# One 16-sequence decoder kernel: decay in PSUM, the C product shared with GpSimd, and the experts' weight matmul on 128 rows

## The chip, the cores and the metric

The kernel runs on one core of a Trainium2 chip. The metric is the device time of one execution in microseconds; lower is better. Engines are called by their names: TensorE (PE in the profile, its weight load PEld), VectorE (DVE), ScalarE (ACT), GpSimd (POOL), SyncE (SP).

## What is computed

The reference is a small decoder of two layers over x of 16 sequences x 128 steps x 256 channels, with a context of the same shape. Six blocks follow each other, each normed and added to x: attention with 4-bit weights, a WKV recurrence, a ternary feed-forward, a selective state space (S6), a long convolution, and a mixture of 16 experts (top 4) with a shared expert. The change touches the state space and the experts. Their core in the reference:

```python
def step(h, inp):                       # S6, n = 16 states, d = 256 channels
    delta_t, B_t, C_t, x_t = inp
    dA = jnp.exp(delta_t[..., None] * A)
    h = h * dA + (delta_t * x_t)[..., None] * B_t[:, None, :]
    y_t = jnp.einsum('bdn,bn->bd', h, C_t)
    return (h, y_t)
...
out = jax.nn.relu(y @ out_proj_weight.T + out_proj_bias)
out = out + D * hidden_states
```

```python
g = jnp.einsum('th,ehi->tei', x, w_gate)      # experts: e = 16, i = 176
u = jnp.einsum('th,ehi->tei', x, w_up)
a = jax.nn.silu(g) * u
a = a * combine[:, :, None]                   # the weight of expert e for token t
y = jnp.einsum('tei,eih->th', a, w_down)
y = y + jax.nn.silu(x @ sw_gate) * (x @ sw_up) @ sw_down
```

## The kernel before

Channels lie on the 128 partitions in CH = 2 halves; the free dimension is time, in NG = 4 groups of GB = 4 sequences, GT = 512 columns a group. The stages run one after the other.

**State-space loop (stage_s6, second block).** A unit k is one group g and one state n: 4 x 16 = 64 units (UNITS). Each engine has its own instruction stream; semaphores order them. In a unit:

- TensorE spreads row n of B over 128 partitions into one of two b banks (`spread`, L1309: a one-hot row `eye` of 64 rows, heads and rests of B and C, against `parts`), four units ahead, and row n of C into one of two c banks, one unit ahead. It then adds the product `hc` into y_bank by an identity matmul (`sum_states`, L1315; float32, so each of the 2 halves is 2 passes). After n = 1 of the next group it projects y with the output weight (`project`, L1324, eight passes into the two banks of o_bank).
- ScalarE copies the b bank to SBUF (`keep_b`, L1360) and makes the decay exp(delta * A) for both halves (L1368) into a ring of 4 in SBUF. At n = 2 it copies y_bank (`keep_y`, L1348), at n = 6 it applies the ReLU (L1354).
- GpSimd multiplies dx by the b row to give u (L1390, 128 x 1024, ring of 4).
- VectorE scans h = h * decay + u over all 1024 columns (L1416; both inputs in SBUF, the first column of each sequence has decay 0), then multiplies h by the c bank into hc, ring of 2 (L1423). After n = 8 it finishes the last group: y = x * D + r (`finish`, L1405).

**Experts (stage_experts, last block).** Hidden units of all experts and the shared one are laid side by side and cut into 5 blocks of 5 tiles. For each block, 4 groups x 5 tiles give 20 units, 100 in all. In a unit TensorE makes six matmuls for gate (L1781 to L1783: head x head, rest x head, head x rest for both channel halves), six for value, one that spreads the experts' weight over the tile's 128 rows (L1813: `pick`, 64 rows, against `parts`, 64 rows), and six for the down projection of the unit two before. ScalarE applies SiLU (L1835), VectorE multiplies by value (L1896) and by weight (L1901), ScalarE and GpSimd split the result into head and rest (L1828, L1857) and split the next block's weights (L1624, L1629). In front of the loop, GpSimd's stream holds only the 16 rests of block 0 (L1629).

## Time and profile before

| | |
|---|---|
| median of 3 runs | 1864.18 us (1859.58 to 1866.79) |
| the profiled execution | 1867.5 us, its span 1865.7 us |
| TensorE busy | 1436.9 us, 77% |
| VectorE busy | 1110.8 us, 60% |
| GpSimd busy | 806.4 us, 43% |
| ScalarE busy | 697.7 us, 37% |
| state-space loop, 889 to 1186 us | 297 us |
| experts' loop, about 1377 to 1850 us | 100 units |

How to read it: the span runs from the first to the last instruction of the profiled execution. A busy share is an average over stages with different limits, so each stage is read by itself: which engine has no idle time in it, and what ends the idle time of the others. TensorE's granted clock is given as a share of full speed; its two levels are 1.2 and 2.4 GHz (0.50 and 1.00), and a value between is a mean over time. Line numbers are those of the kernel before. In rows of the timeline the start of each instruction is exact to 0.01 us, and matmul durations include the pipeline, so distances between starts tell the pace.

### The profile page before, as it was taken

Reading aid. Unit: us, or ns where it says so; the run is one execution under the profiler, and the core shown is the slowest. Engines: PE = TensorE matmul, PEld = TensorE weight load, DVE = VectorE, ACT = ScalarE, POOL = GpSimd, SP = SyncE. Lnnn points to the kernel's source line nnn. Section 1 sums busy time; section 2 is a strip of 40 time slices with the busy share of each in tenths; the row PEclk is TensorE's granted clock in tenths of the full one; section 3 lists DMA queues with packets and bytes.
Section 4 is the critical chain, followed back from the end, with each engine's and each line's share of the span. In section 5 each row is a group of like instructions: output and inputs, shape, how many; then the busy total and the mean of one; then the engine's idle time right before and its main releaser. Section 6 shows DMA issues by size and latency. Waiting matters only on the chain. (4 is left out here: it accounts for less than half of the span.)

```text
span 1865.7 us, 21025 instructions
## 1 busy us (share of the span) xinstructions
PE 1436.9 (77%) x6771; PEld 1049.7 (56%) x6772; DVE 1110.8 (60%) x1517; ACT 697.7 (37%) x1527; POOL 806.4 (43%) x610
## 2 busy tenths in 40 slices
PE   3999999999982232057786877684379999999997
PEld 3888888888872110043222222374247777777775
DVE  5444444444437787984899999769843333333333
ACT  3344444444433247645544443132143232222221
POOL 2332333233113233901998877569234343434321
PEclk8999999999985566587788888787579999999999
DMA  6212011100000200000000000100110101010001
GB/s 190 59 46 46 21 26 45 45 0 0 0 0 1 82 0 1 0 13 0 0 0 0 0 0 1 46 1 0 47 46 1 46 1 46 1 46 0 0 0 45
DMA packets 38214, 42.15 MB, mean 23 GB/s; under 512 B 4880, under 2 KB 34496, under 8 KB 38016
## 3 DMA queue, kind: packets, MB, share of 16 engines
q1 hardware_dynamic: 38144, 41.30, 7.9%
q8 instruction: 34, 0.56, 0.1%
q14 instruction: 36, 0.29, 0.1%
HBM read 39.19 MB, written 2.10 MB: 22 GB/s over the span
## 5 line engine op out<-in xcount | busy, mean ns | idle before, releaser
L1390 POOL TENSOR_TENSOR s_u<-s_dx,s_b_rows 128x1024 f32<-128x1024 f32 x64 | 249.7, 3930 | 36.8 <-ACT s_b_rows L1360 29.0
L1857 POOL TENSOR_TENSOR moe_hidden_rest<-moe_hidden,moe_hidden_head 128x512 fp32r<-128x512 f32 x100 | 128.2, 1282 | 305.4 <-ACT moe_hidden_head L1828 305.4
L1896 DVE TENSOR_TENSOR moe_scaled<-moe_silu,moe_value_bank 128x512 f32<-128x512 f32 x100 | 68.7, 687 | 291.4 <-PE moe_value_bank L1783 291.4
L360 POOL TENSOR_TENSOR attn_probs<-attn_probs,attn_inverse_sums 128x512 f32<-128x512 f32 x64 | 66.7, 1042 | 351.9 <-DVE attn_inverse_sums L514 351.9
L1315 PE MATMUL s_y_bank<-s_hc,all_ident 128*128 128x512 f32 x256 | 162.9, 770 | 71.1 <-DVE s_hc L1423 71.0
L1416 DVE TENSOR_TENSOR_SCAN s_h<-s_decay,s_u 128x1024 f32<-128x1024 f32 x64 | 200.2, 3129 | 5.5 <-ACT s_decay L1368 4.5
L1835 ACT ACTIVATE moe_silu<-moe_gate_bank 128x512 f32<-128x512 f32 x100 | 59.8, 598 | 335.5 <-PE moe_gate_bank L1783 335.5
L1315 PEld LDWEIGHTS s_y_bank<-s_hc,all_ident 128*128 128x128 f32 x256 | 51.9, 225 | 141.4 <-DVE s_hc L1423 94.1
L558 ACT ACTIVATE attn_probs<-attn_s_bank,attn_neg_max 128x128 f32<-128x128 f32 x256 | 90.6, 366 | 66.6 <-DVE attn_neg_max L507 66.6
L531 ACT ACTIVATE attn_probs_turned<-attn_t_bank 128x512 f32<-128x512 f32 x64 | 38.2, 597 | 164.3 <-PE attn_t_bank L398 164.3
L500 DVE TENSOR_SCALAR attn_keys<-attn_k_bank,attn_bk 128x512 f32<-128x512 f32 x64 | 48.0, 750 | 73.2 <-PE attn_k_bank L379 73.2
L1781 PE MATMUL moe_y_bank<-moe_hidden_head,moe_weight_head 128*128 128x512 f32 x200 | 88.4, 442 | 0.9 <-POOL moe_hidden_rest L1857 0.9
L1360 ACT ACTIVATE s_b_rows<-s_b_bank 128x512 f32<-128x512 f32 x64 | 38.1, 596 | 134.9 <-PE s_b_bank L1309 134.9
L1368 ACT ACTIVATE s_decay<-s_delta,s_a 128x508 f32<-128x508 f32 x128 | 84.6, 711 | 10.3 <-DVE s_h L1416 10.3
L507 DVE TENSOR_REDUCE attn_neg_max<-attn_s_bank 128x4 f32<-128x512 f32 x64 | 44.3, 692 | 65.1 <-PE attn_s_bank L444 63.4
L421 PE MATMUL attn_v_bank<-attn_weight_head,attn_xh 128*128 128x256 f32 x256 | 78.3, 306 | 5.7 <-PEq L69 5.7
L1031 PE MATMUL ffn_turn_bank<-all_identb,ffn_q 128*128 128x128 bf16 x128 | 11.2, 237 | 92.8 <-DVE ffn_q L978 92.8
L1423 DVE TENSOR_TENSOR s_hc<-s_h,s_c_bank 128x1024 f32<-128x1024 f32 x64 | 78.1, 1220 | 5.9 <-issue 3.8
L1781 PE MATMUL moe_gate_bank<-moe_xh,moe_weight_head 128*128 128x512 f32 x200 | 79.1, 395 | 1.9 <-PEq L1640 1.8
L1783 PE MATMUL moe_gate_bank<-moe_xl,moe_weight_head 128*128 128x512 f32 x200 | 78.3, 392 | 0.0
L1782 PE MATMUL moe_gate_bank<-moe_xh,moe_weight_rest 128*128 128x512 f32 x200 | 78.3, 392 | 0.0
L1781 PE MATMUL moe_value_bank<-moe_xh,moe_weight_head 128*128 128x512 f32 x200 | 78.1, 390 | 0.0
(303 smaller groups left out, 4111.3 us busy)
## 6 DMA issues: line engine op xcount, KB each, us to landing
moe_raw<-in_moe_gate SPq DMA_DIRECT2D x5, 640.0 KB, 4.2
moe_raw<-in_moe_value SPq DMA_DIRECT2D x5, 640.0 KB, 5.4
moe_raw<-in_moe_down SPq DMA_DIRECT2D x5, 640.0 KB, 7.3
all_x<-in_x SPq DMA_DIRECT2D x4, 512.0 KB, 5.5
all_y<-in_ctx SPq DMA_DIRECT2D x1, 2048.0 KB, 13.0
attn_codes<-in_L_attn_wq_codes SPq DMA_DIRECT2D x8, 256.0 KB, 2.5
attn_scales<-in_L_attn_wq_scales SPq DMA_DIRECT2D x32, 64.0 KB, 3.5
attn_codes<-in_L_attn_wk_codes SPq DMA_DIRECT2D x8, 256.0 KB, 4.1
```

Source lines behind the costliest of these rows:

```text
L421: nc.tensor.matmul(v_bank[:, k * PW:(k + 1) * PW], XH[:, c, b, :], WH[:, w, 4 + c, :], start=c == 0, stop=False)
L558: last = nc.scalar.activation(PR[:, j, b, :], s_bank[:, b * T:(b + 1) * T], ACT.Exp, bias=NM[:, j, b:b + 1], accum_out=SM[:, j, b:b + 1])
L1315: last = nc.tensor.matmul(y_bank[:, c, :], ident[:, :], hc[:, n % 2, c, :], start=n == 0, stop=n == STATES - 1)
L1368: last = nc.scalar.activation(decay[:, k % RING, c, :].rearrange("p (b t) -> p b t", b=GB)[:, :, 1:T], delta[:, c, GB * g:GB * g + GB, 1:T ...
L1390: nc.gpsimd.tensor_tensor(u[:, n % RING, :, :].rearrange("p c (b t) -> p c b t", b=GB), dx[:, :, bass.ds(g * GB, GB), :], b_rows[:, n % (2 ...
L1416: nc.vector.tensor_tensor_scan(h[:, n % 2, :, :].rearrange("p c t -> p (c t)"), decay[:, n % RING, :, :].rearrange("p c t -> p (c t)"), u[ ...
L1423: nc.vector.tensor_tensor(hc[:, n % 2, :, :], h[:, n % 2, :, :], c_bank[n % 2][:, :].unsqueeze(1).to_broadcast([P, CH, GT]), ALU.mult).the ...
L1781: nc.tensor.matmul(out, a_head, b_head, start=first, stop=False)
L1782: nc.tensor.matmul(out, a_rest, b_head, start=False, stop=False)
L1783: return nc.tensor.matmul(out, a_head, b_rest, start=False, stop=last)
L1857: nc.gpsimd.tensor_tensor(HL[:, r, :], hidden[:, r, :], HH[:, r, :].bitcast(F32), ALU.subtract).then_inc(hl_made, 1)
L1896: nc.vector.tensor_tensor(scaled[:, r, :], silu[:, r, :], value_bank[r][:, :], ALU.mult).then_inc(scaled_made, 1)
```

## The change

In the state-space loop:

- decay moves from an SBUF ring of 4 to two PSUM tiles of two banks each. To free the banks, the b spread and the c spread have one bank each (before two), and the projection has no bank of its own: it goes through the b bank in two halves, one after n = 3 and one after n = 5 (PROJECT), each with its ReLU in the next unit; b spreads wait until that ReLU has read the bank (`outs_before`).
- ScalarE makes the decay one unit ahead (`forget(k + 1)`), then, in odd units, copies the c bank to SBUF (`keep_c`), then copies b four units ahead; keep_y moves to n = 0.
- in odd units VectorE multiplies only the first channel half by C, and waits until keep_c has read the bank; GpSimd multiplies the second half from the SBUF copy (`weigh`, 128 x 512), after making u two units ahead. In even units VectorE multiplies both halves as before. TensorE's sum waits for GpSimd's half in odd units.
- the first columns of decay are cleared by two VectorE memsets instead of one by GpSimd; finish is behind n = 9.

In the experts: `pick` and `parts` have 128 rows; rows 64 to 127 are set to zero once by two GpSimd memsets at the start of the stage, and the weight matmul contracts over 128 rows. TensorE waits for the memsets once in front of its loop.

```diff
-        RING = 4
         UNITS = NG * STATES
-        decay, u = (s.sb(n, [P, RING, CH, GT]) for n in ("decay", "u"))
+        U_RING, ROWS, AHEAD = 4, 8, 4
+        u = s.sb("u", [P, U_RING, CH, GT])
...
-        b_rows = s.sb("b_rows", [P, 2 * RING, GT])
-        AHEAD = 3
+        b_rows, c_rows = s.sb("b_rows", [P, ROWS, GT]), s.sb("c_rows", [P, 2, GT])
         y, r = s.sb("y", [P, CH, GT]), s.sb("r", [P, CH, GT])
...
-        b_bank = [s.ps(f"b_bank{k}", [P, GT]) for k in range(2)]
-        c_bank = [s.ps(f"c_bank{k}", [P, GT]) for k in range(2)]
-        y_bank, o_bank = s.ps("y_bank", [P, CH, GT]), s.ps("o_bank", [P, CH, GT])
...
+        decay = [s.ps(f"decay{k}", [P, CH, GT]) for k in range(2)]
+        b_bank, c_bank, y_bank = s.ps("b_bank", [P, GT]), s.ps("c_bank", [P, GT]), s.ps("y_bank", [P, CH, GT])
+        PROJECT = (3, 5)
...
+                def spread_b(k, now):
...
+                    wait(pe, b_kept, k)
+                    wait(pe, o_kept, outs_before(now))
+                    nc.tensor.matmul(b_bank[:, :], eye[:, n:n + 1].to_broadcast([2 * BC, P]),
+                                     parts[:, g * GT:(g + 1) * GT], start=True, stop=True).then_inc(b_made, 1)
+                def spread_c(k):
+                    g, n = k // STATES, k % STATES
+                    wait(pe, weighed0, k)
+                    wait(pe, c_kept, k // 2)
+                    nc.tensor.matmul(c_bank[:, :], eye[:, STATES + n:STATES + n + 1].to_broadcast([2 * BC, P]),
+                                     parts[:, g * GT:(g + 1) * GT], start=True, stop=True).then_inc(c_made, 1)
...
+                    pe.wait_ge(weighed0, k + 1)
                     for c in range(CH):
-                        last = nc.tensor.matmul(y_bank[:, c, :], ident[:, :], hc[:, n % 2, c, :],
+                        if c and shared(k):
+                            pe.wait_ge(weighed1, k // 2 + 1)
+                        last = nc.tensor.matmul(y_bank[:, c, :], ident[:, :], hc[:, k % 2, c, :],
                                                 start=n == 0, stop=n == STATES - 1)
                     last.then_inc(y_made, 1)
...
+                def project(g, e, spread):
...
-                    wait(pe, o_kept, g)
-                    for e in range(CH):
-                        for c in range(CH):
-                            last = nc.tensor.matmul(o_bank[:, e, :], WOT[:, c, e * P:(e + 1) * P], y[:, c, :],
-                                                    start=c == 0, stop=c == CH - 1)
+                    pe.wait_ge(b_kept, spread)
+                    wait(pe, o_kept, CH * g + e)
+                    for c in range(CH):
+                        last = nc.tensor.matmul(b_bank[:, :], WOT[:, c, e * P:(e + 1) * P], y[:, c, :],
+                                                start=c == 0, stop=c == CH - 1)
                     last.then_inc(o_made, 1)
...
+                for k in range(AHEAD):
+                    spread_b(k, 0)
+                spread_c(0)
+                for k in range(UNITS):
+                    g, n = k // STATES, k % STATES
+                    if k + AHEAD < UNITS:
+                        spread_b(k + AHEAD, k)
+                    if k + 1 < UNITS:
+                        spread_c(k + 1)
+                    if n == 0:
+                        wait(pe, y_kept, g)
+                    sum_states(n, k)
+                    if g and n in PROJECT:
+                        project(g - 1, PROJECT.index(n), min(k + AHEAD + 1, UNITS))
+                for e in range(CH):
+                    project(NG - 1, e, UNITS)
...
+                def relu(g, e):
...
+                    act.wait_ge(o_made, CH * g + e + 1)
+                    nc.scalar.activation(r[:, e, :], b_bank[:, :], ACT.Relu, bias=ob[:, e:e + 1]).then_inc(o_kept, 1)
...
+                    wait(act, u_made, k - ROWS + 1)
+                    nc.scalar.activation(b_rows[:, k % ROWS, :], b_bank[:, :], ACT.Copy).then_inc(b_kept, 1)
+                def keep_c(k):
+                    act.wait_ge(c_made, k + 1)
+                    wait(act, weighed1, k // 2 - 1)
+                    nc.scalar.activation(c_rows[:, k // 2 % 2, :], c_bank[:, :], ACT.Copy).then_inc(c_kept, 1)
+                def forget(k):
+                    g, n = k // STATES, k % STATES
+                    wait(act, scanned, k - 1)
+                    for c in range(CH):
+                        last = nc.scalar.activation(
+                            decay[k % 2][:, c, :].rearrange("p (b t) -> p b t", b=GB)[:, :, 1:T],
+                            delta[:, c, GB * g:GB * g + GB, 1:T], ACT.Exp, scale=A[:, c, n:n + 1])
+                    last.then_inc(decayed, 1)
+                act.wait_ge(cleared, 2)
+                forget(0)
+                for k in range(AHEAD):
+                    keep_b(k)
...
+                    if k + 1 < UNITS:
+                        forget(k + 1)
+                    if shared(k):
+                        keep_c(k)
+                    if g and n - 1 in PROJECT:
+                        relu(g - 1, PROJECT.index(n - 1))
+                    if k + AHEAD < UNITS:
+                        keep_b(k + AHEAD)
+                    if g and n == 0:
                         keep_y(g - 1)
...
+                    g = k // STATES
+                    wait(pool, scanned, k - U_RING + 1)
+                    pool.wait_ge(b_kept, k + 1)
+                    nc.gpsimd.tensor_tensor(
+                        u[:, k % U_RING, :, :].rearrange("p c (b t) -> p c b t", b=GB),
+                        dx[:, :, GB * g:GB * g + GB, :],
+                        b_rows[:, k % ROWS, :].rearrange("p (b t) -> p b t", b=GB).unsqueeze(1)
+                        .to_broadcast([P, CH, GB, T]), ALU.mult).then_inc(u_made, 1)
+                def weigh(k):
+                    pool.wait_ge(scanned, k + 1)
+                    pool.wait_ge(c_kept, k // 2 + 1)
+                    wait(pool, y_made, k - 1)
+                    nc.gpsimd.tensor_tensor(hc[:, k % 2, 1, :], h[:, k % 2, 1, :], c_rows[:, k // 2 % 2, :],
+                                            ALU.mult).then_inc(weighed1, 1)
...
+                for k in range(UNITS):
+                    if k + 2 < UNITS:
+                        make_u(k + 2)
+                    if shared(k):
+                        weigh(k)
...
+                    g, n = k // STATES, k % STATES
+                    dve.wait_ge(decayed, k + 1)
+                    dve.wait_ge(u_made, k + 1)
+                    wait(dve, weighed0, k - 1)
+                    wait(dve, weighed1, k // 2 if shared(k) else 0)
+                    nc.vector.tensor_tensor_scan(
+                        h[:, k % 2, :, :].rearrange("p c t -> p (c t)"),
+                        decay[k % 2][:, :, :].rearrange("p c t -> p (c t)"),
+                        u[:, k % U_RING, :, :].rearrange("p c t -> p (c t)"), 0.0, ALU.mult, ALU.add).then_inc(scanned, 1)
+                    dve.wait_ge(scanned, k + 1)
+                    dve.wait_ge(c_made, k + 1)
+                    wait(dve, c_kept, k // 2 + 1 if shared(k) else 0)
+                    wait(dve, y_made, k - 1)
+                    own = 1 if shared(k) else CH
+                    nc.vector.tensor_tensor(hc[:, k % 2, 0:own, :], h[:, k % 2, 0:own, :],
+                                            c_bank[:, :].unsqueeze(1).to_broadcast([P, own, GT]),
+                                            ALU.mult).then_inc(weighed0, 1)
+                    if n == 9 and g:
+                        finish(g - 1)
...
-        pick = s.sb("pick", [2 * ROWS, 2, BH], F32R)
-        parts = s.sb("combine_parts", [2 * ROWS, NB * T], F32R)
-        weights_in, rows_in, rows_set, head_set, rest_set = (
-            s.sem(n) for n in ("weights_in", "rows_in", "rows_set", "head_set", "rest_set"))
+        pick = s.sb("pick", [P, 2, BH], F32R)
+        parts = s.sb("combine_parts", [P, NB * T], F32R)
...
+            nc.scalar.activation(pick[0:2 * ROWS, w, :], raw_rows[:, :], ACT.Copy).then_inc(rows_set, 1)
...
+                nc.gpsimd.memset(pick[2 * ROWS:P, :, :].bitcast(F32), 0.0).then_inc(blanked, 1)
+                nc.gpsimd.memset(parts[2 * ROWS:P, :].bitcast(F32), 0.0).then_inc(blanked, 1)
+                pool.wait_ge(blanked, 2)
...
+                pe.wait_ge(blanked, 2)
```

## Rows read from the trace of the kernel before

**Rows 1.** The head of the view of instruction groups: the span

```profile
core 0 of [0], span 1865.7 us
```

**Rows 2.** Stretches: start:end, us, busy of PE, PEld, DVE, ACT, POOL, PEclk, DMA

```profile
889.00:1186.00 297.00, 223.04 (x406) 79.19 (x406) 285.89 (x134) 123.88 (x201) 249.65 (x64) 0.82 0.00 0
...
969.00:977.00 8.00, 6.39 (x16) 2.75 (x16) 7.93 (x5) 2.78 (x6) 8.00 (x3) 1.00 0.00 0
...
1400.00:1500.00 100.00, 99.96 (x404) 73.78 (x403) 33.74 (x46) 29.84 (x62) 38.22 (x38) 1.00 0.07 22
```

**Rows 3.** Groups by line: out<-in xcount | busy us, mean ns | idle before, releasers

```profile
L1390 POOL TENSOR_TENSOR s_u<-s_dx,s_b_rows 128x1024 f32<-128x1024 f32 x64 | 249.7, 3930 | 36.8 <-ACT s_b_rows L1360 29.0 <-DVE s_h L1416 7.9
L1416 DVE TENSOR_TENSOR_SCAN s_h<-s_decay,s_u 128x1024 f32<-128x1024 f32 x64 | 200.2, 3129 | 5.5 <-ACT s_decay L1368 4.5 <-POOL s_u L1390 1.0
...
L1368 ACT ACTIVATE s_decay<-s_delta,s_a 128x508 f32<-128x508 f32 x128 | 84.6, 711 | 10.3 <-DVE s_h L1416 10.3
L1423 DVE TENSOR_TENSOR s_hc<-s_h,s_c_bank 128x1024 f32<-128x1024 f32 x64 | 78.1, 1220 | 5.9 <-issue 3.8
...
L1360 ACT ACTIVATE s_b_rows<-s_b_bank 128x512 f32<-128x512 f32 x64 | 38.1, 596 | 134.9 <-PE s_b_bank L1309 134.9
```

**Rows 4.** Timeline of VectorE: start, us, engine, line; two scans mid-loop, two late

```profile
992.14 3.12 DVE L1416 TENSOR_TENSOR_SCAN s_h<-s_decay,s_u 128x1024 f32<-128x1024 f32 x1
...
996.44 3.12 DVE L1416 TENSOR_TENSOR_SCAN s_h<-s_decay,s_u 128x1024 f32<-128x1024 f32 x1
...
1177.44 2.28 DVE L1416 TENSOR_TENSOR_SCAN s_h<-s_decay,s_u 128x1024 f32<-128x1024 f32 x1
...
1180.89 2.28 DVE L1416 TENSOR_TENSOR_SCAN s_h<-s_decay,s_u 128x1024 f32<-128x1024 f32 x1
```

**Rows 5.** Views of single lines: duration ns min/median/max; the last a group row

```profile
L1390 POOL TENSOR_TENSOR s_u<-s_dx,s_b_rows x64: 2346/4338/4356, 889.0 to 1169.8; 128x1024 f32<-128x1024 f32 x64
...
L360 POOL TENSOR_TENSOR attn_probs<-attn_probs,attn_inverse_sums x64: 1040/1042/1045, 52.9 to 547.4; 128x512 f32<-128x512 f32 x64
...
L1896 DVE TENSOR_TENSOR moe_scaled<-moe_silu,moe_value_bank 128x512 f32<-128x512 f32 x100 | 68.7, 687 | 291.4 <-PE moe_value_bank L1783 291.4
```

**Rows 6.** Timeline behind n = 1: projection, b spread, its copy, the next b

```profile
972.56 3.60 PE L1324 MATMUL s_o_bank<-s_y,s_out_proj_turned 128*128 128x512 f32 x8
...
976.09 0.50 PE L1309 MATMUL s_b_bank<-s_bc_parts,s_eye 64*128 64x512 f32 x1
...
976.62 0.60 ACT L1360 ACTIVATE s_b_rows<-s_b_bank 128x512 f32<-128x512 f32 x1 [5.22 <-PE s_b_bank L1309]
...
978.66 0.50 PE L1309 MATMUL s_b_bank<-s_bc_parts,s_eye 64*128 64x512 f32 x1
```

**Rows 7.** Timeline of TensorE at half clock: b spread, state sum, next b spread

```profile
930.42 0.79 PE L1309 MATMUL s_b_bank<-s_bc_parts,s_eye 64*128 64x512 f32 x1
...
931.99 3.73 PE L1315 MATMUL s_y_bank<-s_hc,all_ident 128*128 128x512 f32 x4 [0.35 <-DVE s_hc L1423]
...
935.65 0.50 PE L1309 MATMUL s_b_bank<-s_bc_parts,s_eye 64*128 64x512 f32 x1
```

**Rows 8.** Timeline of VectorE: the finish of a group, both halves merged

```profile
1000.74 4.30 DVE L1405 SCALAR_TENSOR_TENSOR all_y<-s_xt,s_skip,s_r 128x512 f32<-128x512 f32 x2
```

**Rows 9.** Timeline of TensorE in the experts' loop around the weight matmul

```profile
1504.56 0.19 PEld L1783 LDWEIGHTS moe_value_bank<-moe_xl,moe_weight_head 128*128 128x128 f32 x1
1504.78 0.39 PE L1783 MATMUL moe_value_bank<-moe_xl,moe_weight_head 128*128 128x512 f32 x1
...
1505.10 0.18 PEld L1813 LDWEIGHTS moe_weight_bank<-moe_combine_parts,moe_pick 64*128 64x128 f32 x1 [0.35 <-issue]
...
1505.53 0.50 PE L1781 MATMUL moe_y_bank<-moe_hidden_head,moe_weight_head 128*128 128x512 f32 x1
...
1505.86 0.39 PE L1782 MATMUL moe_y_bank<-moe_hidden_head,moe_weight_rest 128*128 128x512 f32 x1
...
1509.81 0.18 PEld L1813 LDWEIGHTS moe_weight_bank<-moe_combine_parts,moe_pick 64*128 64x128 f32 x1 [0.35 <-issue]
```

103 lines of the change are left out of this document (23 added, 80 removed).

## The prediction, made before the changed kernel was run

> **What bounds the kernel now.** I looked first at the span [rows 1], then at stretches of it, because the change touches only two of the stages. In the view of stretches the state-space loop holds 297 us of the span, and there VectorE is busy 285.9 us of 297 at a mean clock of 0.82 for TensorE, so VectorE sets its pace; in the experts' stretch TensorE is busy 99.96 of 100 us at clock 1.00, so TensorE does [rows 2]. The groups of the first loop then show how VectorE fills its time: 64 scans of 3.13 us and 64 products of 1.22 us, with 5.5 and 5.9 us of idle time before them; GpSimd's 64 products for u take 3.93 us each on the mean [rows 3]. In order of time one unit lasts 4.30 us (992.14 to 996.44). But the last scans of the loop take only 2.28 us, and their unit 3.45 us (1177.44 to 1180.89) [rows 4]. What differs there is that GpSimd has run out of work. GpSimd's own instruction has the same two faces: 2.35 us at the least, 4.34 us in the median [rows 5]. A scan with both inputs in SBUF and GpSimd's product get in each other's way: scan and u would need 2.28 + 2.35 us alone and both end 0.85 and 1.99 us later. The product with C (one input in PSUM) shows none of this: mean 1.22 us [rows 3] while GpSimd works through nearly all of the loop.
>
> **The change, part by part: the state-space loop.** (1) Decay goes to PSUM, so the scan has one SBUF input. No row has a scan with an input in PSUM. Its ends are 2.28 us (no conflict) and 3.13 us (nothing gained); I take 2.28, because the VectorE product that reads PSUM costs the same 1.22 us beside a working GpSimd throughout. u then goes to 2.35 us. (2) The C product of an odd unit is halved on VectorE: 512 columns took 0.69 us [rows 5], against 1.22. An even unit is then 3.45 us as in [rows 4]; an odd one is 0.53 us shorter, 2.92 us. A pair costs 6.37 us where it cost 8.60. Over 32 pairs: 203.8 against 275.2 us, **-71.4 us**.
>
> Who must keep that pace? GpSimd: two u and one half product a pair. The half product (both inputs SBUF, 512 columns) lies between 1.04 us, the row of the softmax product of that size [rows 5], and half of a hindered u, 2.17; I take 1.04 to 1.2, as nothing hinders it. That is 2 x 2.35 + 1.2 = 5.9 us of 6.37: covered, with 0.5 us left. GpSimd's wait for scan k stands in front of u(k+3), which VectorE wants only three scans later, and TensorE's sum of unit k waits for the half product with the next b and c spreads behind it; it is done about 1.2 us after the scan, 0.1 us before the second half of the sum comes up: nothing. TensorE at full clock: from one b spread to the next 2.57 us (976.09 to 978.66) [rows 6], of 3.19: covered. ScalarE: two exponentials of 0.71, a copy of b at 0.60 [rows 3], and in odd units a copy of c, priced the same: 2.3 us a unit on the mean, covered in sum, but now in a chain. The new wait is VectorE's odd product on keep_c: the exponentials for k+1, then keep_c(k), stand behind keep_b(k+3), which follows TensorE's state sum of unit k-2. Counting from the even product's start at 0: b is spread at 0.07, kept from 0.6 (0.53 behind its matmul [rows 6]), exponentials 1.1 to 2.4, keep_c until 2.95; the product is due at 3.45. Slack 0.5 us at full clock, none at half clock. Writing the exponentials to PSUM has no row; up to 0.25 us more for each would still fit, and less is possible, but ends nothing.
>
> (3) The output projection now shares the one b bank. It runs in halves behind n=3 and n=5, and the next b spread waits for its ReLU. From the end of product n=3 (0): c spread and sum until 2.3; four matmul passes at 0.44 (eight took 3.53, 972.56 to 976.09 [rows 6]) until 4.05; ReLU, priced like the 0.60 copy, until 4.75; b 0.53 to 5.3; keep_b to 5.9; exponentials to 7.2; keep_c to 7.85. The product of n=5 was due at 3.45 + 2.31 = 5.76: VectorE stands 2.05 us. Behind n=5 the same holds for n=7. 2 x 3 groups x 2.05 = **+12.3 us**. Before, two b banks and separate output banks hid all of this. Its ends: 0 (if ScalarE's order leaves room) and 6 x 4 us at half clock.
> (4) The copy of y stands in front of the exponentials at n=0 and keeps c of n=1 late by about 0.9 us: 3 x 0.9 = **+2.7 us**.
> (5) The clock. TensorE stayed at clock 1.00 while busy 6.39 of 8 us [rows 2], which is the share of 2.57 in 3.19; with less to do between sum and product it fell again and again, hence the 0.82 of the loop. At half clock its unit is long: sum to next b 3.66 us, and 5.23 from b to b with one wait within [rows 7]. Such a unit costs up to 2 us. The pauses of each group (the finish, and the project waits) will let it fall; I take six such units, **+12 us**. Ends: 0, and the 0.36 of the time that clock 0.82 means.
> (6) The finish of a group has two SBUF inputs as before and costs its 4.30 us [rows 8] in both. Start (four b spreads one behind the other through one bank) and tail (project, ReLU, project, ReLU instead of both overlapped): **+2 us**, between 0 and 4. The two VectorE memsets of decay's first columns and the wait of ScalarE on them lie in front of GpSimd's first u of 2.35 us: nothing.
> Sum for this loop: -71.4 + 12.3 + 2.7 + 12 + 2 = -42.4 us.
>
> **The change, part by part: the experts' weight.** One unit takes 4.71 us (1505.10 to 1509.81). Of the 19 steps from matmul to matmul in it three are long: 1504.78 to 1505.10 into the 64-row matmul (0.32), 1505.10 to 1505.53 behind it (0.43), and 1505.53 to 1505.86 (0.33) [rows 9]. Together 1.08; the other 16 take 3.63, or 0.227 each, so three ordinary steps would be 0.68: 0.40 us lost. The row on the weight load shows why I put this down to the 64 rows: a 128-row load starts 0.22 us ahead of its matmul, under the one before; the 64-row load starts only with its own matmul, behind 0.35 us of "issue". The waits in the code are no cause: between the gate and value products there is one as well, and no gap. With 128 rows each step should be 0.227: 100 units x 0.40 = **-40 us**, all on the path since TensorE is the bound. Ends: 0 and -43 (19 x 0.227 exactly, and the faster restarts). The other engines keep 4.31 us: VectorE has 1.4 us a unit, ScalarE and GpSimd about 2. The two GpSimd memsets ahead of it stand before weights' rests that wait for ScalarE in any case, and `blanked` is reached long before TensorE's first product: nothing. Without that cover they would cost some 2 us once.
> Here a rule speaks against the change. The Trainium skill ("TensorE: Matmul & The Clock Gate", Part 3) says that a weight load overlaps running matmuls only where its row group differs, and that a matmul of few rows takes as long as one of 128. By it, 64 rows should be the case that overlaps and 128 the one that doesn't, and padding would bring 0 instead of -40. The trace doesn't bear the first half out: every 128-row load in [rows 9] overlaps.
>
> **The sum.** 1867.5 us (profiled execution; its span is 1865.7 [rows 1]) - 42.4 - 40 = 1785.1. The median of the runs is 3.3 us below the profiled one, so **1782 us**.
>
> **The rivals.** A, *the padding brings nothing*: the three gaps come from something else around this matmul. For it: I have no 128-row version of it. Against: the load's own row. Time 1782 + 40 = 1822. B, *the clock stays at 0.82*: 36% of the time at half clock gives 1 / (0.36/5.2 + 0.64/3.19) = 3.71 us a unit, 237 us, a gain of 38; less the 17 us of (3), (4) and (6), less 40: 1803. For it: the pauses in every group; against: clock 1.00 at this load. C, *slower*: the conflict stays although decay lies in PSUM (the scan still takes what GpSimd needs). Then u stays at 4.34 and GpSimd, with the half product on top, becomes the bound: (2 x 4.34 + 1.6) / 2 = 5.15 us a unit against 4.30, +54 us, less 40: 1879. It decides from the point where a unit takes 4.93 us (64 x 0.63 = 40). Against it: the 1.22 us of the C product. The Trainium skill ("SBUF — State Buffer", Who interferes with whom) sides against C too: only a VectorE instruction with two SBUF inputs, or in a two-port mode, contends with GpSimd. No run here has shown it for a scan. D, *better*: (3) to (5) are nearly hidden: 1782 - 25 = 1757.
>
> **How the numbers follow.** Forecast 0.62, A 0.11, B 0.15, C 0.05, D 0.07. The range 1756 to 1815 holds the forecast with the bounds of its terms, B and D; A and C stay out. This kernel's time can be told from no change at about 0.5% (1855 to 1873): faster 0.93, same 0.02, slower 0.05.
>
> **What would show it.** Scan rows at 2.28 us and u at 2.35 us prove (1); 3.1 and 4.3 prove C. Unit lengths of 3.45 and 2.92 us, gaps of about 2 us before the C product of n=5 and n=7, released by ScalarE's copy of c, show (3). The granted clock of the loop tells forecast from B: above 0.9 against 0.82. In the experts a unit of 4.31 us, no "issue" idle before L1813's weight load; 4.71 us is A. I would be wrong most easily in (3) and (5), where short chains over four engines are priced, and if a scan reading PSUM is slow by itself.

## The result, and the profile of the changed kernel

The changed kernel takes 1776.66 us (median of 4 runs, 1773.62 to 1788.48); the kernel before took 1861.88 us beside it (4 runs, 1858.85 to 1866.79). The ratio is 0.9536, with a 95% interval of 0.949 to 0.9582: 4.6% faster. The forecast was 1782 us, 5 us above the median, and its range held. The scan and the weight matmul changed as forecast. The terms of the sum need a closer look, because they missed in both directions and partly cancel, and the runs below found a gain that is given back.

The profiled execution of the changed kernel took 1776.74 us, its span is 1775.0 us. The view of groups by line, in the stretch 889 to 1135 us, answers to [rows 3] (out<-in, count | busy us, mean ns | idle time before them in us, and what ended it). GpSimd's half product L1432 and the copy of c L1385 are new:

```profile
L1422 POOL TENSOR_TENSOR s_u<-s_dx,s_b_rows 128x1024 f32<-128x1024 f32 x64 | 152.1, 2395 | 4.8 <-ACT s_b_rows L1380 4.8
L1464 DVE TENSOR_TENSOR_SCAN s_h<-s_decay,s_u 128x1024 f32<-128x1024 f32 x64 | 146.1, 2282 | 5.9 <-POOL s_u L1422 5.5 <-ACT s_decay L1391 0.3
...
L1391 ACT ACTIVATE s_decay<-s_delta,s_a 128x508 f32<-128x508 f32 x128 | 82.4, 681 | 8.6 <-DVE s_h L1464 8.6
L1473 DVE TENSOR_TENSOR s_hc<-s_h,s_c_bank 128x1024 f32<-128x1024 f32 x64 | 61.1, 954 | 24.5 <-ACT s_c_rows L1385 21.8 <-PE s_c_bank L1327 1.0
...
L1432 POOL TENSOR_TENSOR s_hc<-s_h,s_c_rows 128x512 f32<-128x512 f32 x32 | 40.7, 1271 | 50.3 <-DVE s_h L1464 26.5 <-issue 17.3 <-ACT s_c_rows L1385 6.5
```

The scan fell from 3.13 to 2.28 us on the mean, u from 3.93 to 2.40 us. The price stands in the fourth row: the C product now waits 21.8 us in all for the copy of c. VectorE in order of time shows the pair of units (start, us, engine, line), where [rows 4] showed 4.30 us a unit:

```profile
908.70 2.28 DVE L1464 TENSOR_TENSOR_SCAN s_h<-s_decay,s_u 128x1024 f32<-128x1024 f32 x1
911.01 1.22 DVE L1473 TENSOR_TENSOR s_hc<-s_h,s_c_bank 128x1024 f32<-128x1024 f32 x1
912.15 2.28 DVE L1464 TENSOR_TENSOR_SCAN s_h<-s_decay,s_u 128x1024 f32<-128x1024 f32 x1
914.47 0.69 DVE L1473 TENSOR_TENSOR s_hc<-s_h,s_c_bank 128x512 f32<-128x512 f32 x1
915.07 2.28 DVE L1464 TENSOR_TENSOR_SCAN s_h<-s_decay,s_u 128x1024 f32<-128x1024 f32 x1
```

Even unit 3.45 us, odd unit 2.92 us. The stretches (busy us of PE, PEld, DVE, ACT, POOL, then the granted clock) answer to [rows 2]: 0.94 where the loop had 0.82.

```profile
889.00:1135.00 246.00, 199.90 (x408) 74.07 (x407) 214.09 (x134) 139.06 (x234) 191.60 (x96) 0.94 0.00 0
905.00:955.00 50.00, 43.76 (x94) 16.21 (x94) 47.91 (x31) 32.78 (x56) 45.12 (x24) 1.00 0.00 1
985.00:1005.00 20.00, 14.81 (x23) 5.11 (x22) 15.90 (x11) 8.22 (x15) 12.08 (x6) 0.74 0.00 1
```

And TensorE in the experts' loop, beside [rows 9]: the weight load now starts under the matmul before it, with no idle time, and from one weight matmul to the next is 4.31 us (1500.24 to 1504.55) where it was 4.71:

```profile
1500.02 0.39 PE L1835 MATMUL moe_value_bank<-moe_xl,moe_weight_head 128*128 128x512 f32 x1
1500.02 0.19 PEld L1865 LDWEIGHTS moe_weight_bank<-moe_combine_parts,moe_pick 128*128 128x128 f32 x1
1500.24 0.39 PE L1865 MATMUL moe_weight_bank<-moe_combine_parts,moe_pick 128*128 128x512 f32 x1
...
1500.47 0.39 PE L1833 MATMUL moe_y_bank<-moe_hidden_head,moe_weight_head 128*128 128x512 f32 x1
...
1504.55 0.39 PE L1865 MATMUL moe_weight_bank<-moe_combine_parts,moe_pick 128*128 128x512 f32 x1
```

**Where the time went.** From the first scan to the start of the last finish the loop took 301.1 us before (891.64 to 1192.74) and takes 247.9 us now (894.33 to 1142.27), 53.2 less. The weight matmuls, first to last, took 464.6 us before (1380.4 to 1845.0) and take 426.7 now (1329.1 to 1755.8), 37.9 less. Together that is 91.1 us, against 90.8 between the two profiled executions (1867.5 and 1776.74).

### The profile page after: what moved, and what is told of

The parts are those of the page before. It is cut to its first block and busy times, and to the rows that moved or that the text cites. A ratio compares the mean times of both kernels' runs of the same rounds, so it can differ in the third digit from the quotient of the medians.

```text
span 1775.0 us, 21324 instructions
## 1 busy us (share of the span) xinstructions
PE 1366.7 (77%) x6772; PEld 1047.9 (59%) x6772; DVE 1038.9 (59%) x1519; ACT 712.3 (40%) x1559; POOL 751.6 (42%) x643
## 5 line engine op out<-in xcount | busy, mean ns | idle before, releaser
L1422 POOL TENSOR_TENSOR s_u<-s_dx,s_b_rows 128x1024 f32<-128x1024 f32 x64 | 152.1, 2395 | 4.8 <-ACT s_b_rows L1380 4.8
L1464 DVE TENSOR_TENSOR_SCAN s_h<-s_decay,s_u 128x1024 f32<-128x1024 f32 x64 | 146.1, 2282 | 5.9 <-POOL s_u L1422 5.5
L1335 PE MATMUL s_y_bank<-s_hc,all_ident 128*128 128x512 f32 x256 | 135.1, 652 | 2.0 <-ACT s_y L1370 1.5
L1833 PE MATMUL moe_y_bank<-moe_hidden_head,moe_weight_head 128*128 128x512 f32 x200 | 77.9, 389 | 0.8 <-POOL moe_hidden_rest L1909 0.8
L1835 PE MATMUL moe_value_bank<-moe_xl,moe_weight_head 128*128 128x512 f32 x200 | 78.3, 391 | 0.0
L1834 PE MATMUL moe_value_bank<-moe_xh,moe_weight_rest 128*128 128x512 f32 x200 | 78.3, 391 | 0.0
L1335 PEld LDWEIGHTS s_y_bank<-s_hc,all_ident 128*128 128x128 f32 x256 | 45.8, 199 | 54.3 <-issue 50.0
```

Source lines behind the costliest of these rows:

```text
L1335: last = nc.tensor.matmul(y_bank[:, c, :], ident[:, :], hc[:, k % 2, c, :], start=n == 0, stop=n == STATES - 1)
L1422: nc.gpsimd.tensor_tensor(u[:, k % U_RING, :, :].rearrange("p c (b t) -> p c b t", b=GB), dx[:, :, GB * g:GB * g + GB, :], b_rows[:, k % R ...
L1464: nc.vector.tensor_tensor_scan(h[:, k % 2, :, :].rearrange("p c t -> p (c t)"), decay[k % 2][:, :, :].rearrange("p c t -> p (c t)"), u[:, ...
L1833: nc.tensor.matmul(out, a_head, b_head, start=first, stop=False)
L1834: nc.tensor.matmul(out, a_rest, b_head, start=False, stop=False)
L1835: return nc.tensor.matmul(out, a_head, b_rest, start=False, stop=last)
```

## The experiments

Two things could be tested by doing one part alone: where the scan's gain comes from, and what the padding is worth. Then came the sharing of the C product and the waits of the new order. Line numbers in rows are those of the run's own kernel, a few off the changed kernel's. "The loop" is always the distance from the first scan to the start of the last finish in the profiled execution. In three kernels that have the same state-space loop (the changed one and the two with fewer rows in the experts) it is 247.9, 247.7 and 247.9 us, so a difference of 1 us in it can be read. The intervals of the times are wider: where two versions lie less than about 10 us apart, they touch or overlap, and the size of the effect is read from the loop.

### Decay back in SBUF

```diff
-        decay = [s.ps(f"decay{k}", [P, CH, GT]) for k in range(2)]
+        decay = [s.sb(f"decay{k}", [P, CH, GT]) for k in range(2)]
```

> The changed kernel with one line different: the two decay tiles lie in SBUF, all else (order, half product on GpSimd, one b bank) stays. Theory (scan with two SBUF inputs and GpSimd's products hinder each other): scans back at about 3.1 us, u at 4 us or more; a pair of units has 4.56 us of scan and 4.2 us of GpSimd work that meet, plus 1.75 us that don't, together about 9.8 us, so 4.9 us a unit against 3.19, the loop some 90 to 110 us longer, about 1870 us in all. Rival (the gain came from the shorter VectorE work and the new order, not from where decay lies): scan stays near 2.3 us and the time within 10 us of 1777.

Measured: 1861.57 us (1854.22 to 1878.14), ratio to before 0.9999 (0.9969 to 1.0028). That is the time of before: the experts keep their gain, and the loop takes 334.3 us, 33 more than before and 86 more than in the changed kernel (expected were 90 to 110, and 1870 us in all). The views of the single lines (ns min/median/max), then VectorE and GpSimd over one pair, from their timelines:

```profile
L1422 POOL TENSOR_TENSOR s_u<-s_dx,s_b_rows x64: 2333/4333/4351, 890.0 to 1203.8; 128x1024 f32<-128x1024 f32 x64
L1432 POOL TENSOR_TENSOR s_hc<-s_h,s_c_rows x32: 1257/3245/3262, 903.2 to 1215.0; 128x512 f32<-128x512 f32 x32
L1464 DVE TENSOR_TENSOR_SCAN s_h<-s_decay,s_u x64: 2291/3142/4436, 892.4 to 1211.5; 128x1024 f32<-128x1024 f32 x64
```

```profile
935.89 2.34 POOL L1422 TENSOR_TENSOR s_u<-s_dx,s_b_rows 128x1024 f32<-128x1024 f32 x1
936.06 4.32 DVE L1464 TENSOR_TENSOR_SCAN s_h<-s_decay,s_u 128x1024 f32<-128x1024 f32 x1
938.19 4.34 POOL L1422 TENSOR_TENSOR s_u<-s_dx,s_b_rows 128x1024 f32<-128x1024 f32 x1
941.13 0.69 DVE L1473 TENSOR_TENSOR s_hc<-s_h,s_c_bank 128x512 f32<-128x512 f32 x1 [0.75 <-ACT s_c_rows L1385]
941.73 2.95 DVE L1464 TENSOR_TENSOR_SCAN s_h<-s_decay,s_u 128x1024 f32<-128x1024 f32 x1
942.50 3.25 POOL L1432 TENSOR_TENSOR s_hc<-s_h,s_c_rows 128x512 f32<-128x512 f32 x1
944.71 1.22 DVE L1473 TENSOR_TENSOR s_hc<-s_h,s_c_bank 128x1024 f32<-128x1024 f32 x1
945.87 4.32 DVE L1464 TENSOR_TENSOR_SCAN s_h<-s_decay,s_u 128x1024 f32<-128x1024 f32 x1
```

A pair takes 9.81 us with decay in SBUF, where it takes 6.37 with decay in PSUM. Scan, u and half product all get longer in the median, and nothing else was touched. So the memory that the scan reads decay from is what makes the loop fast; sharing the C product without it makes a pair longer than the 8.60 us of the kernel before. GpSimd, with the half product on top, is busy 309.5 us of the 331 us from 889 to 1220, as rival C had it. The Trainium skill ("SBUF — State Buffer", Who interferes with whom) says that a VectorE instruction with at most one SBUF input, outside the two-port modes, does not contend with GpSimd; for this scan the runs agree.

The rows also show how the two hinder each other: they take turns. The u that starts first (935.89) takes its usual 2.34 us. The scan that starts under it takes 4.32 us: from that u's end (938.23) its own 2.28 us reach to 940.51, and it ended at 940.38. The next u starts under the scan and takes 4.34 us: from the scan's end 2.35 us reach to 942.73, and it ended at 942.53. The half product stands under the next scan in the same way: 944.68 and 1.27 make 945.95, it ended at 945.75. So whichever starts second stands still until the first has ended, and the profile counts that in its duration, not as idle time. The kernel before did the same; its GpSimd rows beside the scan of 996.44 [rows 4], which ended at 999.56:

```profile
993.08 4.33 POOL L1390 TENSOR_TENSOR s_u<-s_dx,s_b_rows 128x1024 f32<-128x1024 f32 x1
...
997.37 4.35 POOL L1390 TENSOR_TENSOR s_u<-s_dx,s_b_rows 128x1024 f32<-128x1024 f32 x1
```

Over both loops this rule gives the end of 276 of the 288 scans, u's and half products to within 0.21 us; of the other twelve, ten stand beside a finish and two started 0.01 us apart. The 0.85 and 1.99 us of the prediction are these waits, not a slower pace.

### The padding alone

The kernel before with the experts' part of the change and nothing else (the diff is the last part of the one shown ahead of the prediction).

> The kernel before with only the experts' part of the change (pick and parts on 128 rows, the two memsets, one wait of TensorE). Theory: experts' unit 4.71 to 4.31 us, 100 units, 1862 to about 1823 us, and no other stage moves. Rival A of the prediction (the gaps are not from the 64 rows): 1862 us. If the two parts of the change help each other, this one alone gives clearly less than 38 us.

Measured: 1822.83 us (1817.94 to 1826.92), ratio 0.9779 (0.9751 to 0.9808), 42 us below the 1864.73 us of the kernel before beside it. From the first weight matmul to the last it is 426.5 us where it was 464.6, 38 us less. In its trace the weight loads start at 1502.16, 1506.46 and 1510.77 us, 4.30 and 4.31 apart. Rival A (padding brings nothing) falls, and the state-space loop keeps its 301.0 us: the two parts of the change neither help nor hinder each other.

### How many rows it takes

The prediction put the gap down to "the 64 rows". Is that a matter of missing rows, or of a limit? Pick and parts of the experts on 96 rows, and later on 72:

```diff
-        pick = s.sb("pick", [P, 2, BH], F32R)
-        parts = s.sb("combine_parts", [P, NB * T], F32R)
+        USED = 3 * ROWS                  # second run: 2 * ROWS + 8
+        pick = s.sb("pick", [USED, 2, BH], F32R)
+        parts = s.sb("combine_parts", [USED, NB * T], F32R)
...
-                nc.gpsimd.memset(pick[2 * ROWS:P, :, :].bitcast(F32), 0.0).then_inc(blanked, 1)
-                nc.gpsimd.memset(parts[2 * ROWS:P, :].bitcast(F32), 0.0).then_inc(blanked, 1)
+                nc.gpsimd.memset(pick[2 * ROWS:USED, :, :].bitcast(F32), 0.0).then_inc(blanked, 1)
+                nc.gpsimd.memset(parts[2 * ROWS:USED, :].bitcast(F32), 0.0).then_inc(blanked, 1)
```

> The changed kernel with pick and parts of the experts on 96 rows instead of 128. Theory (any matmul whose row count differs from its neighbours' can't load its weights under the one before): the same three gaps as with 64 rows, 0.40 us a unit, experts' unit 4.71 us: 1777 + 38 = about 1815. Rival 1 (the loss grows with the rows that are missing): half of it, about 1796. Rival 2 (only 64 rows or fewer are slow): 1777.

Measured: 1780.57 us (1775.54 to 1795.22), ratio 0.957 (0.9497 to 0.9643): my theory of any row count below 128 was wrong, rival 2 (only 64 rows or fewer are slow) right. For 72 rows the expectation was:

> The changed kernel with the experts' pick and parts on 72 rows (64 that hold data, 8 of zeros) instead of 128; the result is the same. Theory after the run with 96 rows: what loses 0.40 us a unit is a switch between a matmul of 64 rows or fewer and one of more, so 72 rows cost nothing: each weight load starts about 0.22 us ahead of its matmul, a unit takes 4.31 to 4.33 us, the time is 1777 to 1781 us. Rival: the loss grows with the rows that are missing (none at 96 or more, some at 72): then there is idle time in front of the weight load again, a unit takes up to 4.71 us, and the time is between 1785 and 1817 us.

Measured: 1778.01 us (1775.18 to 1794.21), ratio 0.9559 (0.9483 to 0.9634). TensorE's timeline, with 96 rows and then with 72:

```profile
1502.81 0.39 PE L1836 MATMUL moe_value_bank<-moe_xl,moe_weight_head 128*128 128x512 f32 x1
1502.82 0.19 PEld L1866 LDWEIGHTS moe_weight_bank<-moe_combine_parts,moe_pick 96*128 96x128 f32 x1
1503.04 0.40 PE L1866 MATMUL moe_weight_bank<-moe_combine_parts,moe_pick 96*128 96x512 f32 x1
```

```profile
1503.79 0.39 PE L1836 MATMUL moe_value_bank<-moe_xl,moe_weight_head 128*128 128x512 f32 x1
1503.79 0.19 PEld L1866 LDWEIGHTS moe_weight_bank<-moe_combine_parts,moe_pick 72*128 72x128 f32 x1
1504.01 0.40 PE L1866 MATMUL moe_weight_bank<-moe_combine_parts,moe_pick 72*128 72x512 f32 x1
```

Both load ahead, and a unit takes 4.33 us in both (1502.82 to 1507.15, 1503.79 to 1508.12), 0.02 more than with 128. So eight more rows are enough, and rows left empty are not what costs. Is it the 64 rows as such, or the change between row counts? The state-space loop of the changed kernel answers, where two 64-row spreads follow each other and a 128-row sum follows them:

```profile
965.46 0.18 PEld L1319 LDWEIGHTS s_b_bank<-s_bc_parts,s_eye 64*128 64x128 f32 x1 [1.67 <-issue]
965.49 0.47 PE L1319 MATMUL s_b_bank<-s_bc_parts,s_eye 64*128 64x512 f32 x1 [0.87 <-ACT s_r L1375]
965.58 0.18 PEld L1327 LDWEIGHTS s_c_bank<-s_bc_parts,s_eye 64*128 64x128 f32 x1
965.80 0.39 PE L1327 MATMUL s_c_bank<-s_bc_parts,s_eye 64*128 64x512 f32 x1
...
966.12 0.30 PEld L1335 LDWEIGHTS s_y_bank<-s_hc,all_ident 128*128 128x128 f32 x2 [0.35 <-issue]
```

The second 64-row load (965.58) starts 0.22 us ahead of its matmul, under the 64-row matmul before it; the 128-row load behind it has the 0.35 us of "issue" that the 64-row load has between 128-row matmuls [rows 9]. So the 0.40 us is the price of changing from more than 64 rows to 64 and back. The Trainium skill ("TensorEngine Tiling (Array Packing)", Key Properties) says that changing the tiling mode drains the engine, and lists (Available Configurations) a mode of 64 rows beside the one of 128; that rule fits these rows, though no run here shows the mode itself. The rule weighed in the prediction ("TensorE: Matmul & The Clock Gate", Part 3, also of the Trainium skill), by which padding should have brought nothing, doesn't fit: it brought 38 us in the experts' loop. The prediction took one sentence of that part; the same part also names loads into a background weight buffer as ones that overlap.

### Without sharing the C product

```diff
         def shared(k):
-            return k % 2 == 1
+            return False
...
-                    wait(pe, c_kept, k // 2)
```

> The changed kernel without the shared C product: VectorE multiplies both halves in every unit, no copy of c, no half product on GpSimd. Decay stays in PSUM. Every unit is then 3.45 us: 64 x 3.45 = 220.8 against 203.8 us, +17 by itself. Theory (the stalls of 2.4 us behind each projection come through the copy of c): the seven such stalls shrink to about 1 us each and those at n=1 go, giving back about 12: +3 to +8 us, about 1783. Rival 1 (the stalls stay, they are the price of the one b bank): +17, about 1794. Rival 2 (sharing is worth nothing here): 1777 or less.

Measured: 1776.96 us (1772.3 to 1778.78), ratio 0.9535 (0.9511 to 0.9559). All 64 units have the whole product on VectorE, 32 x 0.53 = 17 us more work on the engine that bounds the loop, and the time is that of the changed kernel (its loop 247.7 us against 247.9). I had expected about 1783; rival 2 (sharing is worth nothing here) was right. Sharing brings 17 us and costs 17 us. VectorE's waits behind the first projection, then in the changed kernel at the same place:

```profile
971.40 1.22 DVE L1472 TENSOR_TENSOR s_hc<-s_h,s_c_bank 128x1024 f32<-128x1024 f32 x1 [0.19 <-DVE s_h L1463]
972.92 2.29 DVE L1463 TENSOR_TENSOR_SCAN s_h<-s_decay,s_u 128x1024 f32<-128x1024 f32 x1 [0.30 <-ACT s_decay L1390]
```

```profile
968.49 0.69 DVE L1473 TENSOR_TENSOR s_hc<-s_h,s_c_bank 128x512 f32<-128x512 f32 x1 [2.39 <-ACT s_c_rows L1385]
...
977.22 0.69 DVE L1473 TENSOR_TENSOR s_hc<-s_h,s_c_bank 128x512 f32<-128x512 f32 x1 [2.39 <-ACT s_c_rows L1385]
```

The first projection of this group costs 0.49 us here and the second 0.80 (0.54 to 0.86 in the other groups), against 2.39. In all, VectorE's idle time ahead of scans and products, the first scan's wait aside, is 8.5 us here and 24.9 in the changed kernel, and three finishes take 3.51 instead of 4.02 us: 16.4 and 1.5 make 17.9, about the 17 that sharing saves. Sharing makes VectorE's odd product depend on ScalarE's last instruction of a long chain. That chain, in the timeline of the changed kernel behind n = 3:

```profile
962.74 1.88 PE L1344 MATMUL s_b_bank<-s_y,s_out_proj_turned 128*128 128x512 f32 x4
...
964.65 0.69 ACT L1375 ACTIVATE s_r<-s_b_bank,s_out_bias 128x512 f32<-128x512 f32 x1 [2.43 <-PE s_b_bank L1344]
...
965.49 0.47 PE L1319 MATMUL s_b_bank<-s_bc_parts,s_eye 64*128 64x512 f32 x1 [0.87 <-ACT s_r L1375]
...
965.99 0.60 ACT L1380 ACTIVATE s_b_rows<-s_b_bank 128x512 f32<-128x512 f32 x1 [0.65 <-PE s_b_bank L1319]
...
966.49 1.29 ACT L1391 ACTIVATE s_decay<-s_delta,s_a 128x508 f32<-128x508 f32 x2
...
967.70 0.58 ACT L1385 ACTIVATE s_c_rows<-s_c_bank 128x512 f32<-128x512 f32 x1
```

ScalarE, which works in order, does first a copy of b whose u GpSimd begins only at 969.65, while the exponentials and the copy of c, which VectorE needs at once, queue behind it.

### The projection one unit earlier

```diff
-        PROJECT = (3, 5)
+        PROJECT = (2, 4)
```

> The changed kernel with PROJECT = (2, 4) instead of (3, 5): the projection halves run behind even units, so the unit whose c spread comes late is an even one, which needs no copy of c. Theory: the stall per projection falls from 2.4 to about 0.8 us (c spread 0.4, decay of the unit after it 0.4), 6 x 1.6 = about -9 us, 1768. Rival (the stall is the price of the shared bank wherever it stands): within 2 us of 1777.

Measured: 1768.28 us (1765.4 to 1784.63), ratio 0.9488 (0.9465 to 0.9511). The time is as expected, the reason only in part: the first projection of the group costs 1.98 us (0.71 + 0.31 + 0.96, at 963.06, 964.60 and 967.84 us), the second 1.27 (0.30 + 0.97), neither of them some 0.8. The wait is now spread over an even unit and the odd one behind it. The loop is 243.1 us (894.1 to 1137.18), 4.8 shorter, and 1.7 more are gained between it and the long convolution. The profiled execution, 1784.63 us, is the longest of the six: inside the convolution, which the edit doesn't touch, it loses 15 us against that of the changed kernel (VectorE's products there take 53.5 us instead of 37.1).

### The state space's spreads on 128 rows

The same padding as in the experts, on `eye` and `parts` of the state space:

```diff
-        parts = s.sb("bc_parts", [2 * BC, NB * T], F32R)
-        eye = s.sb("eye", [2 * BC, BC], F32R)
+        parts = s.sb("bc_parts", [P, NB * T], F32R)
+        eye = s.sb("eye", [P, BC], F32R)
...
+                nc.gpsimd.memset(parts[2 * BC:P, :].bitcast(F32), 0.0).then_inc(blank, 1)
+                nc.gpsimd.memset(eye[2 * BC:P, :].bitcast(F32), 0.0).then_inc(blank, 1)
+                pool.wait_ge(blank, 2)
...
-    ... .to_broadcast([2 * BC, P])       (in spread_b and in spread_c)
+    ... .to_broadcast([P, P])
```

> The changed kernel with the spreads of the state-space loop on 128 rows too (eye and bc_parts padded with zeros). Theory (a 64-row matmul can't load its weights ahead): b to c spread falls from 0.33 to about 0.23 us, c spread to sum likewise, and the 0.76 us of issue in front of the b spread's load goes; TensorE's unit 2.57 to about 2.2 us. VectorE sets the pace, so only the stalls shrink, by some 0.2 to 0.3 us each: -2 to -4 us, about 1774. Rival (less work of TensorE lets its clock fall more often): same or up to +5 us, with a mean clock below 0.94 in the loop.

Measured: 1769.95 us (1765.32 to 1786.06), ratio 0.9507 (0.9467 to 0.9547). TensorE sets no pace here, so the gain comes only through the chains: the waits behind a projection are 2.20 to 2.27 us instead of 2.39 to 2.46, those at n = 1 are 0.29 instead of 0.69, and behind the first finish 0.57 us is left where one of 3.24 and one of 0.68 stood (behind the second, 1.01 where 0.95 stood). The loop is 241.9 us (890.0 to 1131.92), 6.0 shorter, more than the 2 to 4 expected, 3.4 of it behind that one finish. Its clock stays at 0.94, so the rival falls.

### The chain taken apart

TensorE spreads c before b; ScalarE copies b one unit later, and the ReLU has its place before the copy of c of the unit two behind the projection:

```diff
                 for k in range(UNITS):
-                    if k + AHEAD < UNITS:
-                        spread_b(k + AHEAD, k)
                     if k + 1 < UNITS:
                         spread_c(k + 1)
+                    if k + AHEAD < UNITS:
+                        spread_b(k + AHEAD, k)
...
-                for k in range(AHEAD):
+                for k in range(AHEAD - 1):
                     keep_b(k)
...
                         forget(k + 1)
+                    if g and n - 2 in PROJECT:
+                        relu(g - 1, PROJECT.index(n - 2))
                     if shared(k):
                         keep_c(k)
-                    if g and n - 1 in PROJECT:
-                        relu(g - 1, PROJECT.index(n - 1))
-                    if k + AHEAD < UNITS:
-                        keep_b(k + AHEAD)
+                    if k + AHEAD - 1 < UNITS:
+                        keep_b(k + AHEAD - 1)
```

> The changed kernel with another order and nothing else: TensorE spreads c before b in each unit, ScalarE copies b one unit later (so it never waits for a fresh spread), and the ReLU of a projection half stands two units behind it, after the exponentials and ahead of the copy of c. Theory (the seven stalls of about 2.4 us and the three at n=1 are ScalarE's order: exponentials and copy of c queued behind the ReLU and a b copy that waits for the bank): by the same counting as in the prediction the copy of c after a projection ends at 5.7 where the product is due at 5.76, so the stalls go nearly all: 1777 less 14 = about 1763. Rival (the one b bank costs its time in any order): 1775 or more.

Measured: 1759.65 us (1756.74 to 1770.18), ratio 0.9444 (0.941 to 0.9478), 17 us below the changed kernel. The loop is 232.7 us (892.8 to 1125.49). VectorE's waits for the copy of c fell from 21.8 to 6.3 us. Same instructions, same data, same banks: what cost 15 us was the order on two engines. Which of the three moves brings how much was not run. What is left is 1.2 us behind the second half of each projection and one wait of 2.17 near the end.

With the 128-row spreads on top:

> The two before together. Theory: TensorE's chain is 0.3 us shorter a unit, which gives the new order its margin, also where the clock is low: 2 us under the reordered kernel alone, about 1761. Rival (clock): 3 us above it.

Measured: 1754.72 us (1751.73 to 1755.97), ratio 0.9407 (0.9378 to 0.9437), the fastest version of this study, 4.9 us below the reordered kernel where 2 were expected. The loop is 226.7 us, 6.0 shorter than there (890.3 to 1116.99); the waits of VectorE in it, by what was waited for (us in total, times, longest), in the changed kernel and in this one:

```profile
DVE s_hc L1473 <- ACT s_c_rows L1385: 21.8, 12, 3.2
```

```profile
DVE s_hc L1477 <- ACT s_c_rows L1389: 1.9, 3, 0.7
```

### Sharing once more, in the new order

If sharing cost nothing but waits, it should now be worth its 17 us. So it is taken out of the reordered kernel, and out of the one with 128-row spreads (the edit is that of "Without sharing the C product").

> The reordered kernel without the shared C product: all of it on VectorE. Without sharing the changed kernel was as fast as with it (1777), which I now put down to the stalls behind the copy of c, a price that sharing alone pays. Theory: in the new order the stalls are gone in both, so sharing is worth nearly its full 32 x 0.53 = 17 us: this one about 1763 + 15 = 1778. Rival (sharing is worth nothing because another engine limits): as fast as the reordered kernel.

Measured: 1763.6 us (1760.56 to 1777.18), ratio 0.9466 (0.9428 to 0.9504). Only 4 us slower than with sharing, where I had expected 15: a miss. The second pair:

> The reordered kernel with 128-row spreads, without the shared C product. Without sharing the reordered kernel has no stall that a shorter TensorE chain could cut, so the 128 rows should bring nothing here: 1763, as the one without them (1763.6); the shared one is at 1754.7. Sharing is then worth 8 to 9 us of its 17, the rest being its remaining waits on the copy of c and the dearer finish beside a busier GpSimd. Rival (the 128 rows help the restarts whatever the sharing): 1758, and sharing is worth 4.

Measured: 1761.08 us (1758.32 to 1763.61), ratio 0.9447 (0.9393 to 0.9501), 6.4 us slower than with sharing. Without sharing the 128 rows bring 1.5 us of loop (236.6 to 235.1), nearly all of it in the finishes; the times alone don't tell this from none. The bill shows where the rest of the 17 is. The finish of a group on VectorE, and GpSimd beside it, with sharing (the changed kernel):

```profile
984.20 4.02 DVE L1450 SCALAR_TENSOR_TENSOR all_y<-s_xt,s_skip,s_r 128x512 f32<-128x512 f32 x2
```

```profile
984.88 5.54 POOL L1422 TENSOR_TENSOR s_u<-s_dx,s_b_rows 128x1024 f32<-128x1024 f32 x2
```

and without (reordered, then with 128-row spreads, where GpSimd had 1.11 us of idle time beside it):

```profile
985.40 2.12 DVE L1449 SCALAR_TENSOR_TENSOR all_y<-s_xt,s_skip,s_r 128x512 f32<-128x512 f32 x2
```

```profile
984.51 1.74 DVE L1453 SCALAR_TENSOR_TENSOR all_y<-s_xt,s_skip,s_r 128x512 f32<-128x512 f32 x2
```

The finish is the one VectorE instruction left in the loop with two SBUF inputs (x and r). Three of them cost 4.01 to 4.03 us each with sharing, in the changed kernel and in both reordered ones, and some 2.2 or 1.75 us where sharing doesn't fill GpSimd. The last finish of the loop, with GpSimd done, takes 1.42 us. The difference is again a matter of turns: in the changed kernel both halves of the first finish start under a GpSimd instruction and end 0.55 us behind it (985.46 and 988.22, against 984.91 and 987.67). So in the first pair sharing brings 17, and gives back 3 x 1.8 = 5.4 us in the finishes and 7.7 us in waits before the product (10.0 us of idle time against 2.3): 3.9 left, and the loops differ by 3.9 (232.7 and 236.6 us). In the second pair it gives back 6.8 and 1.9 us: 8.3 left, and the loops differ by 8.4 (226.7 and 235.1).

## Why the prediction was right, and where its terms were off

The prediction's bound holds: VectorE sets the pace of the loop, TensorE that of the experts. By its own steps:

- **(1) and (2), -71.4 us.** Right to the hundredth: scan 2.28 us, even unit 3.45, odd unit 2.92, a pair 6.37. That the scan reading PSUM costs 2.28 was a value chosen between 2.28 and 3.13 by the row of the C product; the run with decay in SBUF shows that the choice rested on the right cause. Under it, the half product was priced at 1.04 to 1.2 and takes 1.27 us, writing the exponentials to PSUM takes 0.68 us where 0.71 stood; neither ends anything.
- **(3), +12.3 us.** The mechanism and the place were right: six waits before the odd product of n = 5 and n = 7, released by ScalarE's copy of c. They last 2.39, 2.39, 2.46, 2.45, 2.45 and 2.45 us, 14.6 in all, 0.34 to 0.41 longer each than the 2.05 forecast. The chain itself was met: counted from the end of the product of n=3 (960.44), the copy of c ends at 7.84 us (968.28), where 7.85 stood. What was missing is the 0.21 us from there to the start of VectorE's product (968.49), and the product was due at 5.65 (966.09), not at 5.76. Two slips stand in the working: 4.05 and 0.60 make 4.65, not 4.75, and 7.85 less 5.76 is 2.09, not 2.05; together they shift the term by less than half a microsecond.
- **(4), +2.7 us.** Three waits of 0.69, 0.68 and 0.68 us at n = 1: 2.05.
- **(5), +12 us, is the term that was most wrong.** The clock of the loop is 0.94. Outside the waits of (3) and (4), six waits remain, at 903.32, 904.85, 908.09, 997.48, 1004.34 and 1065.79 us, of 0.32, 0.31, 0.95, 0.68, 3.24 and 0.95 us: 6.5 us. Six waits were forecast and six came, but at 1.1 us each on the mean instead of 2. The clock falls at the start (0.57 from 889 to 905 us) and behind the finishes (0.74 from 985 to 1005), as said, but not behind the projections (1.00 from 953 to 983, with the first two of them), and the low clock of the start costs only 1.6 us of waits in 16 us.
- **(6), +2 us.** Start: the first scan comes 5.90 us after dx against 4.45 before. Tail: the last finish waits 8.90 us against 8.31. Together 2.04. The finish was taken over at its 4.30 us [rows 8]: 4.02, so 0.8 us in all; what it hides is told above, it could cost half.
- **What the sum left out.** For a profiled execution it gave 1785.1 us, and 1776.74 came, 8.4 less. Before, VectorE stood 3.8 us as "issue" in front of two C products and 1.0 us in front of the second scan, for u [rows 3]. The rows were read, and their going away not counted. They are the whole of what is left: -71.4 + 14.6 + 2.05 + 6.5 + 0.6 - 0.8 = -48.5 against -53.2 measured between first scan and last finish, 4.7 us more. So the forecast was 2.3 us too low by (3) and 2.1 by the experts; it was too high by 0.7 in (4), 5.5 in (5), 0.8 in the finishes, 4.7 left out and about 1 in other stages: 8.4 in all. That the forecast lies 5 us from the median owes something to these cancelling.
- **The experts, -40 us.** 4.31 us a unit, as worked out; 37.9 us less between first and last weight matmul, 38.0 in the run of the padding alone. The two memsets run in idle time of GpSimd (1299.29 for 1.16 us, 1300.39 for 1.80 us, its next work at 1310.02), as said. The cause was told too widely: what costs is the change between 64 rows and more, not a 64-row load by itself; with 72 rows a unit is 0.02 us from that with 128.

Of the rivals, A falls with the padding alone, B with the clock of 0.94. C falls with the scan at 2.28 and u at 2.40 us. Its conflict is real, and one line brings it back: with decay in SBUF a unit takes 4.91 us, a little under C's 5.15 and just at the 4.93 us from which it was to decide, and the time was that of before (1861.57 us). D's condition, (3) to (5) nearly hidden, came about only in the reordered kernels: 1754.72 us.

What the prediction didn't ask is whether each part of the change earns its place. It priced sharing at 0.53 us per odd unit and the waits of (3) as a cost of the one b bank. In the order given they are a cost of the sharing: without it the same b bank and the same projection cost 0.5 to 0.9 us, and the time is the same.

Still open: why the exact length of a wait behind a projection is 2.39 in the first group and 2.45 in the others, whether 65 rows would do as well as 72, and which of the three moves in the order matters most.

## What to carry to other kernels

When VectorE has two SBUF inputs and GpSimd reads SBUF all the time, they take turns, and both rows look slow without any idle time; look for the one operand that can be put in PSUM before moving work between them; here that operand was worth more than all the work moved. When work is shared with another engine, price what the sharing adds to in-order queues (a copy, a wait behind an instruction that isn't urgent) and take the sharing out once as a control: put urgent instructions first, then measure again. A matmul of 64 rows between matmuls of 128 leaves a gap on both sides; look for weight loads with idle time before them and pad with zeros: here 8 rows over 64 were enough. Fewer than 64 rows were not tried.

## What the runs showed of the hardware that was not expected

- Switching TensorE between matmuls of 64 and 128 rows costs 0.40 us for each excursion (4.71 against 4.31 us a unit); with 72, 96 and 128 rows a unit takes 4.33, 4.33 and 4.31 us. Behind a 64-row matmul a 64-row load starts 0.22 us ahead of its own, as 128-row loads do among themselves.
- A scan with both inputs in SBUF and GpSimd's products take turns, and the one that waits shows it as a longer duration: 128x512 takes 1.27 us alone and 3.25 us in the median beside the SBUF scan, 128x1024 takes 2.35 and 4.33, and a scan that starts just behind a u takes 4.32 (4.44 at most) instead of 2.28.
- The finish (two instructions of 128x512 with two SBUF inputs and a scalar) takes 1.42 us with GpSimd done, 1.74 us beside one with gaps and 4.02 us beside a busy one.
- ScalarE's exponential of 508 columns takes 681 ns into PSUM and 708 ns into SBUF, in two kernels that differ only in that. The Trainium skill ("ScalarE: Activation LUTs", Step-by-step: what each stage is for) says that its writes to PSUM are the faster ones; the runs agree, by 4%.
